# Scaling the probabilities of half of the head quarters when they are split, instead of scaling the output of their second product

**Profile.** The page is one execution under the profiler, slowest core; times in us unless marked ns, Lnnn a source line. Parts: engine busy times, 40 slices in busy tenths (PEclk is TensorE's granted clock), DMA queues, the critical chain, the costliest instruction groups (busy, mean ns, idle before and its releaser), DMA issues.

```text
span 2847.4 us, 60943 instructions
## 1 busy us (share of the span) xinstructions
PE 2626.4 (92%) x25216; PEld 1631.1 (57%) x25216; DVE 1549.1 (54%) x2883; ACT 1814.3 (64%) x2576; POOL 1669.9 (59%) x1201
## 2 busy tenths in 40 slices
PE   8487789999999999999999999999999999999798
PEld 5344444565646665466655665466645656467446
DVE  4244565456655666456654656456564566546524
ACT  1176677656776667756676667766676567766341
POOL 0376777646675657746675556756676466755330
PEclk8598899999999999999999999999999999999999
DMA  5278997778866997888967888678968889668703
GB/s 188 65 140 164 171 185 146 154 152 171 180 135 138 178 172 152 145 155 169 184 136 144 159 170 173 137 152 152 195 138 154 154 173 179 138 128 142 171 16 75
DMA packets 1328516, 429.11 MB, mean 151 GB/s; under 512 B 1252336, under 2 KB 1301616, under 8 KB 1324784
## 3 DMA queue, kind: packets, MB, share of 16 engines
q1 hardware_dynamic: 1328240, 425.22, 75.6%
HBM read 100.06 MB, written 23.07 MB: 43 GB/s over the span
## 4 chain that ended last, share of the span: by engine, by line
PE 68%; POOL 7%; DVE 6%; DMA 6%; ACT 5%; issue 4%; SPq 0%; ACTq 0%
PE work L776 38%; PE work L852 12%; PE scores L805 9%; PE scores L776 8%; DMA probs_t<-probs_hl 6%; POOL probs_hl L1217 3%; ACT probs L951 2%; PE work L827 2%; DVE small L1038 1%; ACT probs_hl L965 1%; DVE work L1092 1%; POOL nat L1222 1%; POOL g L1222 1%; DVE x_z L1130 1%; ACT staging L982 1%
## 5 line engine op out<-in xcount | busy, mean ns | idle before, releaser
L1038 DVE TENSOR_REDUCE small<-scores 128x1 f32<-128x1024 f32 x576 | 700.5, 1216 | 657.8 <-PE scores L805 375.2
L1217 POOL TENSOR_TENSOR probs_hl<-probs,probs_hl 128x1024 f16<-128x1024 f32 x477 | 1014.0, 2133 | 51.7 <-ACT probs_hl L965 51.0
L951 ACT ACTIVATE probs<-scores,small 128x1024 f32<-128x1024 f32 x576 | 688.6, 1195 | 516.5 <-DVE small L1043 513.9
L965 ACT ACTIVATE probs_hl<-probs 128x1024 f16<-128x1024 f32 x512 | 535.5, 1046 | 10.4 <-DMA probs_t<-probs_hl 6.6
L1228 POOL TENSOR_TENSOR att_u<-pv_staging,att_u 128x256 f16<-128x256 f32 (+1 forms) x171 | 92.0, 549 | 597.0 <-DVE pv_staging L1084 591.9
L776 PE MATMUL work<-z,wqkv_pair 128*128 128x512 f16 x1536 | 373.7, 398 | 67.0 <-POOL z L1253 28.5
L805 PE MATMUL scores<-nat 64*128 64x512 f16 x3072 | 383.5, 383 | 37.0 <-ACT probs L951 36.7
L852 PE MATMUL work<-probs_t,nat 128*64 128x256 f16 x6144 | 369.0, 278 | 45.3 <-DMA probs_t<-probs_hl 45.3
L852 PEld LDWEIGHTS work<-probs_t,nat 128*64 128x64 f16 x6144 | 345.3, 112 | 51.6 <-DMA probs_t<-probs_hl 32.4
L776 PE MATMUL work<-probs_t,att_u 128*128 128x128 f16 x6144 | 353.9, 219 | 2.4 <-DMA probs_t<-probs_hl 2.4
L776 PEld LDWEIGHTS work<-probs_t,att_u 128*128 128x128 f16 x6144 | 343.7, 98 | 15.1 <-issue 11.1
(11 more groups left out here) (119 smaller groups left out, 2586.1 us busy)
## 6 DMA issues: line engine op xcount, KB each, us to landing
wide<-w_wide SPq DMA_DIRECT2D x23, 1024.0 KB, 6.0
wide<-x SPq DMA_DIRECT2D x21, 1024.0 KB, 6.1
wqkv_pair<-w_pairs SPq DMA_DIRECT2D x32, 512.0 KB, 4.9
y<-x_z SPq DMA_DIRECT2D x32, 512.0 KB, 5.0
probs_t<-probs_hl SPq DMA_TRANSPOSE x576, 4.5
wqkv_pair<-w_pairs SPq DMA_DIRECT2D x32, 256.0 KB, 3.9
z_staging<-x SPq DMA_DIRECT2D x32, 256.0 KB, 3.7
att_u<-x SPq DMA_DIRECT2D x16, 512.0 KB, 4.8
```

Source lines behind the costliest of these rows:

```text
L951: nc.scalar.activation(probs32[k % P32_SLOTS], scores[:, k % BANKS0, :, :].rearrange("p a t -> p (a t)"), ACT.Exp, bias=exp_bias[:, k % BA ...
L965: nc.scalar.activation(probs_hi[k % BOTH_SLOTS], probs32[k % P32_SLOTS], ACT.Copy, scale=scale)\
L1038: v.tensor_reduce(neg_max[:, k % BANKS0:k % BANKS0 + 1], scores[:, k % BANKS0, :, :], AX.XY, ALU.max, negate=True).then_inc(neg_max_done, 1)
L1217: g.tensor_tensor(probs_lo[k % BOTH_SLOTS], probs32[k % P32_SLOTS], probs_hi[k % BOTH_SLOTS], ALU.subtract).then_inc(lo_by_gpsimd, 1)
```

**Timings so far.**

- time, median of 3 runs: 2849.14 us (2849.07 to 2849.25)
- the profiled execution: its own time, and its span: 2849.48 us, 2847.4 us
- TensorE matmul busy: 2626.4 us (92%)
- TensorE weight load busy (runs beside the matmuls): 1631.1 us (57%)
- VectorE busy: 1549.1 us (54%)
- ScalarE busy: 1814.3 us (64%)
- GpSimd busy: 1669.9 us (59%)
- mean granted TensorE clock: 0.962
- chain that ended last, share by engine: TensorE 68%, GpSimd 7%, VectorE 6%, DMA 6%, ScalarE 5%

**Reference program.**

```python
def L0(x, ...):                       # 8 heads of 64 channels, T = 1024
    xn = group_norm(x, norm_w, norm_b)
    qkv = einsum('oc,bchw->bohw', qkv_w, xn).reshape(B, 3 * C, T) + qkv_b[None, :, None]
    q, k, v = split(qkv.reshape(B * heads, 3 * ch, T), 3, axis=1)
    w = einsum('bct,bcs->bts', q * scale, k * scale)
    w = softmax(w, axis=-1)
    a = einsum('bts,bcs->bct', w, v)
    h = einsum('oc,bchw->bohw', proj_w, a.reshape(B, C, H, W)) + proj_b[None, :, None, None]
    return x + h

def L1(x, ...):                       # one head of 512 channels, T = 1024
    hn = group_norm(x, gn_gamma, gn_beta)
    q, k, v = conv1x1(hn, q_w, q_b), conv1x1(hn, k_w, k_b), conv1x1(hn, v_w, v_b)
    attn = softmax(einsum('bci,bcj->bij', q, k) * c ** -0.5, axis=-1)
    return x + conv1x1(einsum('bcj,bij->bci', v, attn), proj_w, proj_b)

y = L1(L0(x))
```

**Change tried.** Quarters 3 to 10 of the 16 of each batch (units 12 to 43) are treated as layer 1's units are. Each unit's row sum is inverted by itself and scaled by 4096 (two small VectorE instructions for each unit, where a pair of units had one), ScalarE's high half is scaled by it and comes behind the next unit's exponential instead of ahead of it, and the low half is one VectorE instruction. These quarters have no spreads, and their output leaves PSUM in two VectorE steps, the high half and the low half, both scaled by 1/4096; GpSimd has no part in it. Quarters 0 to 2 and 11 to 15 keep the raw form, with GpSimd's low halves throughout; the five slots of a period in which VectorE made the low half of a raw unit are gone.

```diff
 PV0_LAG = 5
+NORMED = range(3, 11)
...
-DVE_LO_AT = (13, 15, 17, 19, 21)
...
+def normed(layer, u):
+    return layer == 1 or u // 4 in NORMED
+
 for _slot, _k in UNIT_NO.items():
     _layer, _u = unit_at(*_slot)
-    if _layer == 1 or (has_l1(_slot[0]) and _slot[1] in DVE_LO_AT):
+    if normed(_layer, _u):
         LO_DVE_NO[_k] = len(LO_DVE_NO)
+        INV1_NO[_k] = len(INV1_NO)
     else:
         LO_POOL_NO[_k] = len(LO_POOL_NO)
-    if _layer == 1:
-        INV1_NO[_k] = len(INV1_NO)
-    else:
         if _u % 2 == 1:
             INV0_NO[(_slot[0], _u // 2)] = len(INV0_NO)
...
                 def pv0_piece(piece):
...
-                    pe.wait_ge(inv0_done, INV0_NO[(b, 2 * q + 1)] + 1)
                     bank_free(piece)
                     out = bank(piece)
-                    for i, tile in enumerate(order):
-                        for head in range(2):
-                            rows = slice(head * CH, head * CH + CH)
-                            spread_inverse(out[rows, (2 + i) * P:(3 + i) * P], row_cols(0, 2 * q + tile).start + head, CH)
+                    if q not in NORMED:
+                        pe.wait_ge(inv0_done, INV0_NO[(b, 2 * q + 1)] + 1)
+                        for i, tile in enumerate(order):
+                            for head in range(2):
+                                rows = slice(head * CH, head * CH + CH)
+                                spread_inverse(out[rows, (2 + i) * P:(3 + i) * P], row_cols(2 * q + tile).start + head, CH)
...
                     scale = 1.0
-                    if layer == 1:
+                    if normed(layer, u):
                         act.wait_ge(inv1_done, 2 * INV1_NO[k] + 2)
-                        scale = row_inv[:, row_cols(1, u)]
+                        scale = row_inv[:, row_col(layer, u)]
...
                 for b, s in ALL_SLOTS:
                     back = earlier(b, s, 1)
-                    if back in UNIT_NO and unit_at(*back)[0] == 0:
+                    if back in UNIT_NO and not normed(*unit_at(*back)):
                         split_hi(UNIT_NO[back], *unit_at(*back))
                     if (b, s) in UNIT_NO:
                         exponentials(UNIT_NO[(b, s)], *unit_at(b, s))
-                    if back in UNIT_NO and unit_at(*back)[0] == 1:
+                    if back in UNIT_NO and normed(*unit_at(*back)):
                         split_hi(UNIT_NO[back], *unit_at(*back))
...
+                def split_lo(k, layer, u):
                     dve.wait_ge(hi_done, k + 1)
-                    v.scalar_tensor_tensor(probs_lo[k % BOTH_SLOTS], probs32[k % P32_SLOTS], row_inv[:, row_cols(1, u)],
+                    v.scalar_tensor_tensor(probs_lo[k % BOTH_SLOTS], probs32[k % P32_SLOTS], row_inv[:, row_col(layer, u)],
                                            probs_hi[k % BOTH_SLOTS], ALU.mult, ALU.subtract).then_inc(lo_by_vector, 1)
-
-                def split_lo0(k):
-                    dve.wait_ge(hi_done, k + 1)
-                    v.tensor_tensor(probs_lo[k % BOTH_SLOTS], probs32[k % P32_SLOTS], probs_hi[k % BOTH_SLOTS],
-                                    ALU.subtract).then_inc(lo_by_vector, 1)
...
                 def att_of_pv0(piece):
-                    n = PV0_NO[piece]
+
                     out = bank(piece)
                     dve.wait_ge(piece_done, PIECE_NO[piece] + 1)
+                    if piece in PV0_NORMED_NO:
+                        for cols, hi in att_homes(piece, 0):
+                            last = v.tensor_scalar(hi, out[:, cols], 1.0 / PSC, None, ALU.mult)
+                        last.then_inc(att_hi, 1)
+                        dve.wait_ge(att_hi, PV0_NORMED_NO[piece] + 1)
+                        for (cols, hi), (_, lo) in zip(att_homes(piece, 0), att_homes(piece, 1)):
+                            last = v.scalar_tensor_tensor(lo, out[:, cols], 1.0 / PSC, hi, ALU.mult, ALU.subtract)
+                        last.then_inc(evacuated, 1)
+                        return
...
                     back = earlier(b, s, 1)
-                    if back in UNIT_NO and unit_at(*back)[0] == 1:
-                        invert_sum1(UNIT_NO[back], unit_at(*back)[1])
+                    if back in UNIT_NO and normed(*unit_at(*back)):
+                        invert_sum(UNIT_NO[back], *unit_at(*back))
                     back = earlier(b, s, 2)
                     if back in UNIT_NO:
                         layer, u = unit_at(*back)
-                        if layer == 1:
-                            split_lo1(UNIT_NO[back], u)
+                        if normed(layer, u):
+                            split_lo(UNIT_NO[back], layer, u)
                         elif u % 2 == 1:
                             invert_sums(UNIT_NO[back], u // 2)
-                        if layer == 0 and UNIT_NO[back] in LO_DVE_NO:
-                            split_lo0(UNIT_NO[back])
...
                     for piece in PIECES_AT[(b, s)]:
-                        if piece[0] == "pv0":
+                        if piece in PV0_RAW_NO:
                             lo_of_att(piece)
```

More of the change, by code:

```diff
@@ L212 @@
 INV0_NO, INV1_NO, LO_DVE_NO, LO_POOL_NO = {}, {}, {}, {}
+def normed(layer, u):
+    return layer == 1 or u // 4 in NORMED
 for _slot, _k in UNIT_NO.items():
     _layer, _u = unit_at(*_slot)
-    if _layer == 1 or (has_l1(_slot[0]) and _slot[1] in DVE_LO_AT):
+    if normed(_layer, _u):
         LO_DVE_NO[_k] = len(LO_DVE_NO)
+        INV1_NO[_k] = len(INV1_NO)
     else:
         LO_POOL_NO[_k] = len(LO_POOL_NO)
-    if _layer == 1:
-        INV1_NO[_k] = len(INV1_NO)
-    else:
         if _u % 2 == 1:
             INV0_NO[(_slot[0], _u // 2)] = len(INV0_NO)
+PV0_RAW_NO = {piece: i for i, piece in enumerate(piece for piece in PV0_NO if piece[2] not in NORMED)}
+PV0_NORMED_NO = {piece: i for i, piece in enumerate(piece for piece in PV0_NO if piece[2] in NORMED)}
 def tile_slots(d):
@@ L601, in build @@
         proj_scaled, resid_done = sem("proj_scaled"), sem("resid_done")
-        nrm_copied, att_lo = sem("nrm_copied"), sem("att_lo")
+        nrm_copied, att_hi, att_lo = sem("nrm_copied"), sem("att_hi"), sem("att_lo")
         y_scaled = sem("y_scaled")
@@ L620, in cols_of, with row_cols, row_col @@
             return slice(half * HALF, half * HALF + HALF)
[L622 to L626, removed]
+        def row_cols(tile):
+            return slice(2 * (tile % 4), 2 * (tile % 4) + 2)
+        def row_col(layer, u):
+            first = row_cols(u // 2).start + u % 2 if layer == 0 else 8 + u % 4
+            return slice(first, first + 1)
         def split_home(piece, s):
@@ L895, in proj_piece @@
                     if o == 0:
-                        pe.wait_ge(att_lo, PV0_NO[("pv0", b, PAIRS * QUARTERS - QUARTERS + 2 * half + 1)] + 1)
+                        pe.wait_ge(att_lo, PV0_RAW_NO[("pv0", b, PAIRS * QUARTERS - QUARTERS + 2 * half + 1)] + 1)
                         if half == 0:
@@ L946, in exponentials @@
                 def exponentials(k, layer, u):
-                    col = row_cols(0, u // 2).start + u % 2 if layer == 0 else row_cols(1, u).start
                     act.wait_ge(bias_done, k + 1)
@@ L954, in exponentials @@
                                          scale=exp_scale[:, layer:layer + 1],
-                                         accum_out=row_sum[:, col:col + 1]).then_inc(exp_done, 1)
+                                         accum_out=row_sum[:, row_col(layer, u)]).then_inc(exp_done, 1)
                 def split_hi(k, layer, u):
@@ L1047, in invert_sums, with invert_sum @@
                     dve.wait_ge(exp_done, k + 1)
-                    cols = row_cols(0, tile)
+                    cols = row_cols(tile)
                     v.reciprocal(row_inv[:, cols], row_sum[:, cols]).then_inc(inv0_done, 1)
-                def invert_sum1(k, u):
+                def invert_sum(k, layer, u):
                     dve.wait_ge(exp_done, k + 1)
-                    cols = row_cols(1, u)
+                    cols = row_col(layer, u)
                     v.reciprocal(row_inv[:, cols], row_sum[:, cols]).then_inc(inv1_done, 1)
@@ L1056, in invert_sum1 @@
                     v.tensor_scalar(row_inv[:, cols], row_inv[:, cols], PSC, None, ALU.mult).then_inc(inv1_done, 1)
-                def split_lo1(k, u):
+                def split_lo(k, layer, u):
                     dve.wait_ge(hi_done, k + 1)
-                    v.scalar_tensor_tensor(probs_lo[k % BOTH_SLOTS], probs32[k % P32_SLOTS], row_inv[:, row_cols(1, u)],
+                    v.scalar_tensor_tensor(probs_lo[k % BOTH_SLOTS], probs32[k % P32_SLOTS], row_inv[:, row_col(layer, u)],
                                            probs_hi[k % BOTH_SLOTS], ALU.mult, ALU.subtract).then_inc(lo_by_vector, 1)
-                def split_lo0(k):
-                    dve.wait_ge(hi_done, k + 1)
-                    v.tensor_tensor(probs_lo[k % BOTH_SLOTS], probs32[k % P32_SLOTS], probs_hi[k % BOTH_SLOTS],
```

(7 more changed lines are left out.)

**After the run.** Run time went down by 0.64%.

The changed kernel takes 2829.51 us (median of 6 runs, 2826.47 to 2835.34) against 2849.11 us for the kernel before in the same comparison: ratio 0.9936, 95% interval 0.9922 to 0.9949. By the ratio it is about 18 us faster, by the two medians 19.6 us.

A forecast was written before the change was run, and what follows sets the result against it. TensorE was taken to bound the kernel where the change acts. From 2849 us, 31 for the spreads came off, 5 was added for VectorE's late units and 5 taken off for GpSimd's relief: 2818 us, range 2802 to 2838.

The forecast's parts named there:

- The direction: Whole kernel: faster by over 0.2%, chance 0.87; within 0.2%, 0.05; slower, 0.08.
- The size of what TensorE sheds: Spreads of 8 quarters in each of 8 batches removed from TensorE: 31 us by starts, at most 42 by busy time.
- what VectorE's new load costs: VectorE, in order: next row maxima stand behind the low halves and some units come late, 5 us lost.
- VectorE's load: VectorE gets about 45 us more a period over roughly 170 us, from 51% to near 78% busy; it fits.
- The relief: GpSimd, where TensorE idled 4.3 us, loses five slow low halves or more: 5 us back over the batches.
- The strongest way to the other side: Normalised units' longer chain delays row maxima or transposes; TensorE waits 1 us in each of 64 quarters: 2882 us; slower 0.08.

**Why the prediction was right, and where it was wrong.**

**The direction and its cause were right.** The forecast was 2818 us (2802 to 2838), from TensorE being the bound and 64 quarters each losing 0.49 us of small fp32 matmuls; measured were 2829.5 us, about 18 us less than before and not 31. The main cause of the gain is the TensorE time of these small matmuls (the spreads), and it is shown: with the four small matmuls put back into each of these quarters and all else left as changed, the kernel took 2848.4 us, ratio 1.0005 (0.9994 to 1.0016) to the kernel before.

**The size of what TensorE sheds was nearly right.** The forecast took the time from the first spread to the product's start (0.49 us), not the busy time of the eight records (0.66 us), because the rest overlaps: 31 us. With only the spreads left out of the kernel before, it took 28 us less (ratio 0.9901, 0.9888 to 0.9915). In its trace the lead (by how much the same piece of TensorE's work starts earlier than in the kernel before) grows by 0.49 or 0.50 us at the start of seven of the eight products of a period, and by 0.23 us at the one in slot 47, where the transposed probabilities come late. The forecast took TensorE for the bound there from windows that end at 1250 us, but the last two of the eight products start behind them, and TensorE already waited before the first of the two in the kernel before:

```profile
1259.87 2.81 PE L852 MATMUL work<-probs_t,nat 128*64 128x256 f16 x48 [0.58 <-DMA probs_t<-probs_hl]
...
1282.23 2.79 PE L852 MATMUL work<-probs_t,nat 128*64 128x256 f16 x48
```

**The term that failed is what VectorE's new load costs.** The forecast gave 5 us to low halves that stand in front of the next row maximum, and no rows it showed led to that size. The mechanism is the one that acts, but by the traces it takes about 2.1 us in each of the seven middle periods, 14.5 us, behind the second products of slots 32, 37 and 42. The chain there: VectorE makes a low half (1.28 us) between two row maxima, so these follow each other by 2.84 us, where they do by 1.65 us with the low halves on GpSimd; the second exponential waits for VectorE and comes later; ScalarE's high half (1.14 us) and then its copy of a TensorE result out of PSUM come behind it; and TensorE, two PSUM banks for all this work, waits until that copy has freed the bank (0.42 us at slot 32). With the low halves put back on the engines that made them before (GpSimd's without the scale) and the high halves still scaled, these waits were gone (0.07 us a period) and the ratio was 0.9917 for the changed kernel's 0.9936. The cost was not in VectorE's load, which the forecast put too high: 45 us more a period and 78% busy, where it rose by 36.5 us (1841.0 less 1549.1, over eight) and to 72%. It was in what stood behind each low half.

**Why so much is lost: the spreads hid the lateness.** At slot 32 the copy ends 7.27 us after the scores of slot 31 start (1183.93 less 1176.66) and the next piece could start at about 6.83 us (the run without the wait has 1181.16 less 1174.33). With the 0.49 us of spreads in front, that is 7.32 us, 0.05 us behind the copy. With the spreads put back the trace has just that: the copy ends at 7.26 us, the next piece starts at 7.32 us, and nobody waits. So the 0.49 us of that quarter is turned into a wait, and the same happens at slot 37; at slot 42, where the copy is later still, about 0.6 us more is lost. The run with the spreads put back shows it: VectorE carries the same load, and only 0.64 us a period is lost at these three places, not 2.07, nearly all of it at slot 42 and next to nothing at slots 32 and 37. The two parts of the change therefore don't add up: removing the spreads is worth 28 us under VectorE's old load, and 20 us under the new one (1.0005 less 0.9936). Here the two intervals, 0.11% to each side of 1.0005 and 0.13% of 0.9936, leave the 20 us uncertain by some 5.

**The relief was also sized too small, and its way was not the one read.** The forecast gave back 5 us for GpSimd's lighter queue, from a window where GpSimd was busy 41.81 us and TensorE idled 4.3 us. Of these, 3.65 us were one wait for VectorE, which has to empty a PSUM bank; GpSimd's low half acts on it at one remove, as two casts of VectorE took 3.22 us beside it and 1.29 us without it. In slots 17 to 23 the changed kernel gains 1.57 us a period beside the spreads, 11 us over the seven. About 0.9 us of it is this wait (3.22 us now) with the slow stretch behind it: the granted clock was 0.50 for 3.4 us there, where it was for 6.8 us before. Some 1.1 us more came in all three measured kernels with the scaled form and in neither of the two experiments without it, and 0.4 us was lost again. Moving the low halves alone, with nothing scaled and the spreads kept, cut that wait to 1.79 us, left the clock at 1.00, and made the kernel 7 us faster (ratio 0.9976, 0.9964 to 0.9988). That was expected to be slower, since the losses behind slots 32 to 42 had been taken for a cost of the move by itself; they are that only where the spreads don't stand in front.

**The first period gives almost nothing.** The forecast gave period 0 the same eight times 0.49 us as the others. With nothing of layer 1 beside it, TensorE there waits for ScalarE and for the transposes; the changed kernel gains 0.46 us in it, while the kernel with only the spreads left out gains 3.53 us and the one with low halves on GpSimd 3.20 us. These are single executions, and with the low halves moved alone period 0 was 6 us longer in an execution from the upper end of its runs, at a lower granted clock (0.85 for 0.88 between 200 and 400 us); that VectorE's low halves cost 3 us there fits but isn't settled.

**The account.** Periods 1 to 7: 24.0 us from the product starts, 11.0 us from slots 17 to 23, 14.5 us lost behind slots 32, 37 and 42, 1.2 us in all other places together, which is 19.3 us; period 0 and the ends add 1.2 us, and the profiled spans differ by 20.5 us. The forecast had 31 us for the spreads, 5 us lost and 5 us won. That its two sizes for VectorE's cost and the relief were both too small, by 9.5 and 6 us, is luck as far as the total goes: they largely cancel. The strongest way to the other side, a wait of 1 us in each normalised quarter, came in three of eight, at 0.5, 0.5 and 1.1 us.

**What stays open.** Whether the scaled form itself (two small VectorE instructions for each unit, a high half of 1137 ns for 1048, behind the exponential) costs anything: the kernel with low halves on GpSimd and scaling took 0.9917 and the one with only the spreads left out 0.9901, intervals that overlap, and their profiled spans are 2820.5 and 2820.6 us. Which part of the scaled form brings its 1.1 us a period in slots 17 to 23, the output's low half taken off GpSimd or VectorE's own shorter way out of PSUM, was not taken apart.

**What to carry to other kernels.**

Time taken out of the bounding engine is worth what stands behind it allows: before work moves to another engine in the same change, look at how far ahead of need that engine's results and its successors' are (here 0.05 us, once the load was moved and before the spreads were gone), since the removed work may be what hides their lateness. An engine busy at 72% can still cost the bounding engine time when it runs in order and a result that is needed now stands behind one that could wait; count the gap between two urgent instructions, not the load. Changes that touch the same slack don't add up, so measure each part alone and both together. And ask of a busy engine what runs slower beside it: GpSimd's low half cost TensorE time through VectorE's casts.

**What the runs showed of the hardware.**

VectorE's low half has two SBUF inputs, and it and GpSimd's instructions held each other up. In the changed kernel (start us, length us):

```profile
1116.24 2.14 DVE L1070 SCALAR_TENSOR_TENSOR probs_hl<-probs,small,probs_hl 128x1024 f16<-128x1024 f32 x1
```

```profile
1116.14 1.15 POOL L1266 TENSOR_TENSOR x_z<-z_staging,x_z 128x512 f16<-128x512 f32 x1 [0.36 <-DVE x_z L1145]
1117.25 2.14 POOL L1235 TENSOR_TENSOR nat<-staging,nat 128x512 f16<-128x512 f32 x1
```

VectorE's instruction takes 2.14 us where its median is 1.28, with GpSimd's first one (ends 1117.29) in its way; GpSimd's next one then takes 2.14 us where its median is 1.16, and ends about one of its own lengths after VectorE's (1118.38). Over the execution GpSimd's low halves of q, k and v rose from 1158 to 1408 ns on average, 48 us in 192 instructions, with GpSimd idle enough to bear it; with VectorE's low halves put back on GpSimd the mean was 1230 ns. The Trainium skill, SBUF — State Buffer, "Who interferes with whom", describes one port pair that VectorE and GpSimd share as an exclusive lock, and its "Terms" say that the loser blocks rather than sharing bandwidth. By that rule the two instructions should run one after the other, and the trace agrees, nearly to the full length: they run longer than their medians by 0.86 and 0.98 us, while the other still ran for 1.05 and 1.13 us of theirs.

VectorE's casts from fp32 to fp16 were held up as well: the two of 128x512 ahead of the `pv_staging` wait took 3.3 us together, on average over seven periods, with GpSimd's low half beside them in the kernel before, and 1.4 us with the low halves moved to VectorE.

A wait of TensorE was followed by more than its own length. In the five kernels where it waited 3.1 to 4.1 us for `pv_staging`, the granted clock was at 1.2 GHz for 3.4 or 6.8 us beside or right behind 32 of the 35 waits (seven in each profile); where it waited 1.5 to 1.8 us, with only the low halves moved, it was so at none of the seven.
